# A gated cross-attention and expert block: the folded bias moved into feature 255 of the second norm

## What was changed

The expert weights are shifted so that feature 255 isn't needed: with a row's sum zero, `y @ w = y @ (w - w[255])`. Its place holds 1.0 in the norm and `expert_b` in the weights; `out_b` enters each second fold product by one more matmul with two rows, nonzero in row 255 of the result. GpSimd now scales and shifts a whole expert (four operations of 128x256 behind a small one) before ScalarE casts it, where it scaled a unit behind ScalarE's cast.

```diff
-            sp.wait_ge(bias_step, 4)
-            sp.wait_ge(c_ready, NT)
-            for h in range(2):
-                sp.dma_start(bias2[h:h + 1, :].rearrange("a (e o) -> a e o", e=NE),
-                             bias_hl[:, h, :]).then_inc(bias_spread, 16)
...
-            split_weight(KH, eb[:, :, :], eb_hi[:, :, :], eb_lo[:, :, :])
...
+            def weight_shift(e):
+                w = e % WS
+                pool.wait_ge(ew_loaded[w], 16 * (e // WS + 1))
+                nc.gpsimd.tensor_scalar(last_col[:, w, :], ew[:, w, :, D - 1], W_SCALE, None, ALU.mult).then_inc(col_ready, 1)
+                pool.wait_ge(col_ready, e + 1)
+                for c in range(KH):
+                    nc.gpsimd.tensor_scalar(ew[:, w, c, :], ew[:, w, c, :], W_SCALE, last_col[:, w, c:c + 1],
+                                            ALU.mult, ALU.subtract).then_inc(wT_scaled, 1)
...
             def weight_low(n):
                 unit = ew[:, n // KD % WS, :, n % KD * P:(n % KD + 1) * P]
                 pool.wait_ge(wT_hi_done, n + 1)
-                nc.gpsimd.tensor_scalar(unit, unit, W_SCALE, None, ALU.mult).then_inc(wT_scaled, 1)
-                pool.wait_ge(wT_scaled, n + 1)
                 nc.gpsimd.tensor_tensor(weights(n, 1), unit, weights(n, 0), ALU.subtract).then_inc(wT_lo_done, 1)
...
+            weight_shift(0)
             for n in range(NU):
+                if n % KD == KD - 1 and n + 1 < NU:
+                    weight_shift(n // KD + 1)
                 weight_low(n)
                 if n >= 3:
                     scatter(n - 3)
...
-            def weight_high(n, slot, k, uses):
-                act.wait_ge(ew_loaded[slot], 16 * uses)
+            def weight_high(n, slot, k, e):
+                unit = ew[:, slot, :, k * P:(k + 1) * P]
+                act.wait_ge(wT_scaled, KH * (e + 1))
                 if not below(n, WU):
                     act.wait_ge(c_ready, n - WU + 1)
-                nc.scalar.activation(weights(n, 0), ew[:, slot, :, k * P:(k + 1) * P], ACT.Copy,
-                                     scale=W_SCALE).then_inc(wT_hi_done, 1)
+                if k == KD - 1:
+                    nc.scalar.activation(unit[:, :, P - 1:P], eb[:, :, bass.ds(e, 1)], ACT.Copy, scale=W_SCALE).then_inc(wT_bias, 1)
+                    act.wait_ge(wT_bias, e + 1)
+                nc.scalar.activation(weights(n, 0), unit, ACT.Copy).then_inc(wT_hi_done, 1)
...
-            def folded_bias():   # four operations on 8x256, behind step 5
+            def out_bias():      # seven on 2x256 or smaller, in the same place: W_SCALE*out_b as ob_hl, ob_row
...
+            nc.vector.memset(y2[:, :, D - 1:D], 1.0).then_inc(one_ready, 1)
...
                 m = 0
+                if n % KD == KD - 1:
+                    nc.tensor.matmul(ps[:, FOLD_BANKS[n % 4], 0:O], ob_row[:, :], ob_hl[:, :], start=True, stop=False)
                 for c in range(KH):   # in fold_products
...
-            bias_products()
...
-            def slot_bias(s):
-                if s >= 2:
-                    pe.wait_ge(o_done, s - 1)
-                w = 2 * O if s < NP else O
-                nc.tensor.matmul(ps[:, O_BANKS[s % 2], 0:w], ones16[0:2, :], bias2[:, slot_columns(s)], start=True, stop=False)
-
             def slot_products(s):
                 w = 2 * O if s < NP else O
                 columns = slot_columns(s)
+                if s >= 2:
+                    pe.wait_ge(o_done, s - 1)
                 pe.wait_ge(zT_lo_done, s + 1)
```

More of the change, by code:

```diff
@@ L127, in bass_flamingo_gated_block @@
         srt_id = p_lo[:, :, :].rearrange("p j t -> p (j t)")[:, 0:NSL * ROW * 2].bitcast(I32).rearrange("p (s w) -> p s w", w=ROW)
-        bias2 = p_hi[0:2, 0, 0:NE * O]
         assert NSL * ROW * 2 <= (NF - KH) * T and NU - WU <= NT and NU == NT
@@ L137, in bass_flamingo_gated_block @@
         y2T = late[:, 4 * D:8 * D].bitcast(F16).rearrange("p (b s k t) -> p b s k t", b=4, s=2, k=KD)
-        bias_f = late[0:NE, 8 * D:9 * D]
-        bias_hl = late[0:NE, 9 * D:10 * D].bitcast(F16).rearrange("e (s o) -> e s o", s=2)
         rest = 10 * D
@@ L150, in bass_flamingo_gated_block @@
         eb = sb("eb", [P, KH, NE], F32)
-        eb_hi = sb("eb_hi", [P, KH, NE], F16)
-        eb_lo = sb("eb_lo", [P, KH, NE], F16)
-        ob = sb("ob", [NE, O], F32)
+        ob = sb("ob", [2, O], F32)
+        ob_hi = sb("ob_hi", [2, O], F16)
+        ob_hl = sb("ob_hl", [2, O], F16)
+        ob_row = sb("ob_row", [2, P], F16)
+        ob_turn = sb("ob_turn", [2, 1], F32)
+        last_col = sb("last_col", [P, WS, KH], F32)
         gw = sb("gw", [P, KD, NE], F32)
@@ L219, in bass_flamingo_gated_block @@
         ps = stack.enter_context(nc.psum_tensor("ps", [P, 8, BANK], F32))
-        C_BANKS, FOLD_BANKS, T_BANKS, G_BANK, R_BANK, BIAS_BANK = (7, 5), (2, 3, 4, 7), (6, 0), 1, 0, 4
+        C_BANKS, FOLD_BANKS, T_BANKS, G_BANK, R_BANK = (7, 5), (2, 3, 4, 7), (6, 0), 1, 0
         O_BANKS = (5, 1)
@@ L235, in bass_flamingo_gated_block @@
         slot_loaded = [sem(f"slot_loaded{s}") for s in range(NSL)]
-        ctx_loaded, small_loaded, ow_loaded, bias_loaded, bias_spread = sems(
-            "ctx_loaded small_loaded ow_loaded bias_loaded bias_spread")
+        ctx_loaded, small_loaded, ow_loaded, bias_loaded = sems(
+            "ctx_loaded small_loaded ow_loaded bias_loaded")
         sorted_out, padded, out_stored = sems("sorted_out padded out_stored")
@@ L249, in bass_flamingo_gated_block @@
         rz_ready, ctxn_done, ctxn_hi_done, ctxn_ready = sems("rz_ready ctxn_done ctxn_hi_done ctxn_ready")
-        bias_acc, bias_step, rest_ready = sems("bias_acc bias_step rest_ready")
-        wT_scaled, wT_hi_done, wT_lo_done, fold_ready, fold_hi_done, fold_lo_done = sems(
-            "wT_scaled wT_hi_done wT_lo_done fold_ready fold_hi_done fold_lo_done")
+        bias_step, one_ready, rest_ready = sems("bias_step one_ready rest_ready")
+        col_ready, wT_scaled, wT_bias, wT_hi_done, wT_lo_done, fold_ready, fold_hi_done, fold_lo_done = sems(
+            "col_ready wT_scaled wT_bias wT_hi_done wT_lo_done fold_ready fold_hi_done fold_lo_done")
         c_ready, x1_done, b6_done, b2_done, bsd_ready, brs_done, bnmr_ready = sems(
@@ L301, in _ @@
             sp.dma_start(ctx[0:REST, NF, :], ctx_rest).then_inc(ctx_loaded, 16)
-            sp.dma_start(ob[:, :], out_b.rearrange("(a o) -> a o", a=1).broadcast_to([NE, O])).then_inc(bias_loaded, 16)
+            sp.dma_start(ob[:, :], out_b.rearrange("(a o) -> a o", a=1).broadcast_to([2, O])).then_inc(bias_loaded, 16)
             sp.wait_ge(empty_ready, 2)
@@ L449, in _ @@
             pool.wait_ge(small_loaded, 80)
-            split_weight(KH, eb[:, :, :], eb_hi[:, :, :], eb_lo[:, :, :])
-            split_weight(KH + 1, gw[:, :, :], gw_hi[:, :, :], gw_lo[:, :, :])
+            split_weight(KH, gw[:, :, :], gw_hi[:, :, :], gw_lo[:, :, :])
             nc.gpsimd.tensor_scalar(gb[:, :], gb[:, :], W_SCALE, None, ALU.mult).then_inc(w_ready, 1)
@@ L591, in slot_norm @@
                     act.wait_ge(zT_ready, s - 3)
-                nc.scalar.activation(y2[:, s % 4, :], srt[:, s, 0:D], ACT.Identity, bias=srt[:, s, R_NMR:R_NMR + 1],
+                nc.scalar.activation(y2[:, s % 4, 0:D - 1], srt[:, s, 0:D - 1], ACT.Identity, bias=srt[:, s, R_NMR:R_NMR + 1],
                                      scale=srt[:, s, R_RS:R_RS + 1]).then_inc(z_act, 1)
@@ L611, in _ @@
             y2T_out(0, 0)
-            weight_high(0, 0, 0, 1)
-            weight_high(1, 0, 1, 1)
+            weight_high(0, 0, 0, 0)
+            weight_high(1, 0, 1, 0)
             step(2, 0)
@@ L620, in _ @@
                     step(4 * h + m, m % 2)
-                    weight_high(4 * h + m, m // KD, m % KD, h + 1)
+                    weight_high(4 * h + m, m // KD, m % KD, 2 * h + m // KD)
             act.wait_ge(gscale_ready, 3)
@@ L761, in fold_lo_part @@
                                                in1=fold_hi[:, k, w], op0=ALU.mult, op1=ALU.subtract).then_inc(fold_lo_done, 1)
-            def folded_bias():
-                dve.wait_ge(ctxn_done, NS)
-                dve.wait_ge(bias_acc, 1)
+            def out_bias():
                 dve.wait_ge(bias_loaded, 16)
-                nc.vector.scalar_tensor_tensor(out=bias_f, in0=ps[0:NE, BIAS_BANK, 0:O], scalar=C_UNSCALE, in1=ob[:, :],
-                                               op0=ALU.mult, op1=ALU.add).then_inc(bias_step, 1)
[L770 to L775, removed]
+                dve.wait_ge(consts_ready, 11 + NE + GROUP + 1)
+                nc.vector.tensor_scalar(ob[:, :], ob[:, :], W_SCALE, None, ALU.mult).then_inc(bias_step, 1)
+                nc.vector.tensor_scalar(ob_turn[:, :], lane[0:2, :], -2.0, 1.0, ALU.mult, ALU.add).then_inc(bias_step, 1)
+                nc.vector.memset(ob_row[:, :], 0.0).then_inc(bias_step, 1)
+                dve.wait_ge(bias_step, 3)
+                nc.vector.tensor_copy(ob_hi[:, :], ob[:, :]).then_inc(bias_step, 1)
```

(24 more changed lines are left out.)

## The program it belongs to

```
x   = x + tanh(g_xattn) * attention(ctx, layernorm(x))      # x: 2048 x 256, ctx: 1601 x 256
#     scores = ctx @ layernorm(x).T, softmax over the 2048 rows, then its transpose times ctx
y   = layernorm(x)                                          # the second norm
idx = argmax(y @ gate_w + gate_b)                           # one of 8 experts per row
sel = y @ expert_w[idx] + expert_b[idx]                     # 256 -> 512
x   = x + tanh(g_ffn) * (sel @ out_w + out_b)               # 512 -> 256
```

## Baseline

| what | us |
|---|---|
| median of 3 runs | 223.74 |
| the profiled execution, and its span | 223.69, 221.9 |
| PE (TensorE) busy | 204.5 (92%) |
| DVE (VectorE) / POOL (GpSimd) / ACT (ScalarE) busy | 162.5 / 155.3 / 113.3 |
| PE busy, 130 to 194 us (attention steps and fold products) | 64.00 of 64.00 |
| PE busy, 105 to 113 us | 7.47 of 8.00 |
| granted TensorE clock, mean | 0.995 of 2.4 GHz |

### Profiler output for the unedited kernel

How to read it: one execution, slowest core, us unless ns; L and a number is a source line. 1 busy time by engine, 2 the same in 40 slices (tenths; PEclk the granted TensorE clock), 3 DMA queues, 4 the chain that set the end, 5 groups by cost and what they waited for, 6 DMA issues and landing times.

```text
span 221.9 us, 5308 instructions
## 1 busy us (share of the span) xinstructions
PE 204.5 (92%) x1546; PEld 142.8 (64%) x1546; DVE 162.5 (73%) x521; ACT 113.3 (51%) x175; POOL 155.3 (70%) x202
## 2 busy tenths in 40 slices
PE   1989989999999999979999999999999999999960
PEld 1975434444434445858789889989998887556640
DVE  1699586989889989775977866767677876586740
ACT  2266595877778777836234343333435334345410
POOL 2357958989999776794968777888788800337773
PEclk9999999999999999999999999999999999999997
DMA  6999999990000230010023133130400224565221
GB/s 168 373 320 339 320 293 308 322 274 9 0 0 0 73 116 0 3 54 8 12 87 121 38 131 82 60 118 26 135 31 25 75 73 113 132 169 168 89 86 38
DMA packets 24180, 26.57 MB, mean 120 GB/s; under 512 B 2630, under 2 KB 22562, under 8 KB 24164
## 3 DMA queue, kind: packets, MB, share of 16 engines
q1 hardware_dynamic: 22212, 21.88, 33.6%
q0 software_dynamic: 1680, 4.22, 5.2%
q10 hardware_dynamic: 272, 0.26, 0.5%
HBM read 12.65 MB, written 13.76 MB: 119 GB/s over the span
## 4 chain that ended last, share of the span: by engine, by line
PE 65%; DVE 12%; POOL 10%; ACT 4%; issue 4%; DMA 2%; POOLq 1%; DVEq 0%; SPq 0%; ACTq 0%
PE ps L1124 21%; PE ps L1041 20%; PE ps L1100 9%; PE ps L1250 6%; PE ps L1228 2%; DVE smax L724 2%; POOL p_lo L393 2%; DMA xr<-in_x_dram 2%; POOL cT_hi L389 2%; ACT prob L539 2%; PE ps L1241 2%; PE ps L1134 1%; PE ps L1028 1%; DVE stat L658 1%; POOL ow_lo L433 1%
## 5 line engine op out<-in xcount | busy, mean ns | idle before, releaser
L1124 PE MATMUL ps<-cT_hi,p_hi 128*128 128x256 f16 x208 | 56.2, 273 | 1.8 <-POOL cT_lo L466 1.6
L1124 PE MATMUL ps<-cT_hi,p_lo 128*128 128x256 f16 x194 | 52.8, 272 | 0.0
L1124 PE MATMUL ps<-cT_lo,p_hi 128*128 128x256 f16 x194 | 52.8, 272 | 0.0
L495 POOL DMA_INDIRECT out_dram<-p_lo x19 | 18.9, 993 | 22.4 <-DVE p_lo L952 17.2
L539 ACT ACTIVATE prob<-ps,nbias 128x2048 f32<-128x2048 f32 (+1 forms) x13 | 25.6, 1968 | 16.2 <-DVE nbias L727 12.7
L474 POOL TENSOR_SCALAR stage<-stage 128x512 f32<-128x512 f32 x16 | 23.8, 1489 | 13.2 <-ACT p_hi L561 8.5
L724 DVE TENSOR_REDUCE smax<-ps 128x2048 f32 (+2 forms) x12 | 27.5, 2291 | 5.2 <-PE ps L1041 5.1
L1041 PE MATMUL ps<-yT_hi,cT_hi 128*128 128x512 f16 (+1 forms) x104 | 28.7, 379 | 1.4 <-ACT prob L539 1.0
L1041 PE MATMUL ps<-yT_hi,cT_lo 128*128 128x512 f16 (+1 forms) x104 | 28.7, 379 | 0.0
L1041 PE MATMUL ps<-yT_lo,cT_hi 128*128 128x512 f16 (+1 forms) x104 | 28.6, 379 | 0.0
L542 ACT ACTIVATE p_hi<-prob 128x2048 f32 (+2 forms) x13 | 24.8, 1911 | 1.3
(11 more groups left out here) (178 smaller groups left out, 454.4 us busy)
## 6 DMA issues: line engine op xcount, KB each, us to landing
sorted_rows<-empty SPq DMA_DIRECT2D x4, 2201.5 KB, 21.3
stage<-in_L_ffn_expert_w_t_dram SPq DMA_DIRECT2D x8, 512.0 KB, 4.1
p_lo<-sorted_rows SPq DMA_DIRECT2D x19, 129.5 KB, 2.2
xr<-in_x_dram SPq DMA_DIRECT2D x3, 512.0 KB, 6.5
ctx<-in_ctx_dram SPq DMA_DIRECT2D x1, 1536.0 KB
stage<-in_ctx_t_dram SPq DMA_DIRECT2D x1, 768.0 KB, 8.6
stage<-in_ctx_t_dram SPq DMA_DIRECT2D x1, 577.0 KB, 9.5
xr<-in_x_dram SPq DMA_DIRECT2D x2, 256.0 KB, 4.1
```

The costliest lines, as they stand in the source:

```text
L495: nc.gpsimd.indirect_dma_start(out_rows, bass.IndirectOffsetOnAxis(ap=srt_id[:, s, R_ID:R_ID + 1], axis=0), srt[:, s, 0:D], None, bounds_c ...
L1124: ins = nc.tensor.matmul(ps[:, C_BANKS[b], 0:D], left[0:right.shape[0], j, bass.ds(i * P, P)], right, start=j == 0 and m == 0, stop=j == N ...
```

## A guess before measuring

TensorE was taken to bound the kernel from the first attention step through the fold products, then GpSimd's output scatters. The terms -0.8 - 1.0 + 1.7 + 1.3 + 0.2 summed to +1.4 us, 225.1 us, range 223.3 to 226.7.

## On the chip

Run time went up by 4.2%.

The changed kernel takes 233.31 us (median of 4 runs, 233.25 to 233.36) against 223.86 us before: ratio 1.042 (95% interval 1.040 to 1.044), 9.5 us slower. Predicted were 225.1 us, 223.3 to 226.7.

A forecast was written before the change was run, and what follows sets the result against it.

The forecast's parts named there:

- The shift was priced at 3.2 us an expert: Start of the attention: shifting the whole first expert on GpSimd takes about 3.2 us from 101.3, at 1.49 us for 512 elements.
- Later shifts were said to fit into GpSimd's idle time: Attention, experts after the second: their shifts on GpSimd fit into its idle time, with no time added.
- The delay at the start of the attention, 1.3 us: ScalarE's casts wait for the first expert's shift and delay the root at 105.15; second expert repeats it partly: +1.3 us.
- Removing the bias products was said to give and cost nothing: Ahead of the attention: the 12 bias products and the bias DMA lie in waits of others, so removal changes nothing.
- 0.8 us gained in the softmax: GpSimd's split of the expert bias leaves the chain, 1.0 us long; TensorE idles about as long there: 0.8 us gained.
- +1.7 us for eight two-row matmuls: Fold products: eight get a matmul with two rows, at 0.21 us each, adding 1.7 us.
- -1.0 us for three in the slots: Between fold products: three middle bias matmuls go, at 0.32 us each, gaining 1.0 us.
- The last 15 bias matmuls go without gain: Last 15 slots: bias matmuls of 0.21 us go without gain, since GpSimd's scatters at 1.29 us a slot set the end.
- 0.2 us for VectorE's longer work on the output bias: VectorE's bias work gets longer and adds 0.2 us.
- The range's upper end, 226.7 us: Whole kernel: the slowest time in the predicted range, 223.3 to 226.7 us; slower than before was given 0.63.
- The other side, 222.6 us: Whole kernel: shifts run faster and two-row matmuls cost 0.11 us, so only gains stay: 222.6 us; any faster result had 0.13.

## Review

### Why the prediction was wrong

The change was forecast to cost 1.4 us and cost 9.5 (233.31 us against 223.86, ratio 1.042, interval 1.040 to 1.044). The main cause is the shift of the expert weights on GpSimd, put ahead of ScalarE's cast in a form that is slow: with the shift left out, GpSimd scaling a unit behind ScalarE's cast as before, and all else of the change in place, the kernel took 226.7 us, so the shift makes 6.6 us. With the same shift written as an addition of the negated column, nothing else changed, it took 229.0 us, so 4.3 us of them are the subtracting form's.

- *The shift was priced at 3.2 us an expert, from the old scale's 1.49 us for 512 elements.* This step failed first. Each of its four operations of 128x256 took 1.14 us, 4.5 us in all. In one kernel with four forms side by side, times an immediate minus a per-partition value took 1.15 us, plus the same value 0.48, two per-partition operands 0.55 and an immediate alone 0.85. The Trainium skill, GPSIMD Engine Reference, section 3.1 (elementwise), gives about 1.8 cycles an element at 1.2 GHz as the best case, an estimate of 0.38 us for 256. The adding form came near it here, at 0.48 us, the subtracting one took three times as much, and the measurement decides.
- *Later shifts were said to fit into GpSimd's idle time.* This step failed most in microseconds. The loop that the shift closes was not summed. With two buffers and the shift ahead of the low part that frees one, load 4.1, column 0.3, shift 4.5 and low part 1.15 us follow each other: 10.2 us an expert in the trace, while TensorE needs 9.1 for its two steps. Five laps from 117.57 to 168.54 us took 10.2 us each, 1.1 too many. TensorE waited 5.5 us in all for the gate's and the transposes' inputs, 1.7 of them at 113.98 us, ahead of these laps. Of the 6.9 us that the attention took longer than with the shift left out (75.7 against 68.8 in the traces), 4.5 came behind 119 us. With the operations cut to 0.85 us by leaving the subtraction out the loop went under 9.1 us, and the kernel took 227.7 us. Moving the shift behind the low part did take the load out of the loop, but gave a longer one of 12.5 us through ScalarE's two casts, and 248.8 us.
- *The delay at the start of the attention, 1.3 us.* The mechanism was right: ScalarE's casts, waiting for the shift, held up its square root for the third tile's second norm. The term was mis-sized. That root came at 107.4 us instead of 105.15, but with the shift left out it came at 106.5 as well, behind the low clock, so 0.9 us of the 2.3 is the shift's. The second expert's shift held ScalarE for another 3.9 us, and the fifth root came at 118.85 us against 116.46 with the shift left out: 2.4 us for the start, not 1.3.
- *Removing the bias products was said to give and cost nothing.* It failed on the cost. They filled part of TensorE's wait for the last context tile. Without them it lasted 3.1 us instead of 1.6, and behind it the granted clock was 0.58 over four microseconds, most of them at 1.2 GHz, with 24 matmuls done instead of 37. Twelve unread products put into that place of the kernel with the adding form brought 1.00 back in its trace, and the median went from 229.0 to 227.4 us. The two traced executions took the same, 228.2 us, since what was gained at the start was lost to longer laps later.
- *0.8 us gained in the softmax by GpSimd's split of the expert bias leaving.* Mis-sized: the attention's first product behind that wait started at 97.71 instead of 97.99 us, 0.3 us earlier. The chain of before had run over GpSimd there, the one of after runs over TensorE's score products.
- *The fold products, +1.7 us for eight two-row matmuls and -1.0 us for three in the slots.* The direction was right, net +0.7. The added ones were mis-sized: a two-row matmul among others costs 0.32 us (0.21 to the next and 0.1 around it), the price that the prediction itself took for those removed, and eight cost 2.6 us. The three in the slots gave back 0.42 each, 1.3 in all. With the shift left out the stretch took 29.35 us against 28.2, +1.2. In the kernel after it was +2.2, as waits left from the attention reached into it.
- *The last 15 bias matmuls go without gain.* Right: from ScalarE's copy of the fifth slot's transposes to the end it took 27.7 us before and after, at 1.29 us a scatter, though TensorE's turn of a slot fell from 1.23 to 0.91 us.
- *0.2 us for VectorE's longer work on the output bias.* About right: TensorE's one wait for a transpose of the second norm was 0.5 us with the shift left out against 0.2 before.
- *The range's upper end, 226.7 us*, left no room for a loop. The terms priced apart from the shift were forecast at +0.1 us in sum; the kernel without the shift, which has only them, took 226.7 us, +3.0. *The other side, 222.6 us*, doesn't follow from its own terms: -0.8 - 1.0 + 8 x 0.11 is -0.9 us, which is 222.8, and it lies below the range stated.

Open: of the 6.6 us of the shift, 2.2 remain with the adding form (2.8 in the attention of the two traces). Its trace shows a VectorE operation of 8 elements that takes 1.13 us instead of 0.23 twice while GpSimd's low part runs. The laps of two steps in which that happens take 10.1 us, the one between them 9.07, which accounts for about 2.0 us; no run took the collision away. It also fits that multiplying by an immediate alone, with a longer shift of 3.3 us, gave a shorter time, 227.7 us against 229.0: in its trace no such held operation starts behind 120 us.

### What to carry to other kernels

When work moves ahead of a consumer on a busy engine, write down the loop from the load to what frees its buffer and sum it, since an engine with idle time can still be the slowest loop. Take the duration of an elementwise operation on GpSimd from a row of the same operations and operand kinds; a subtraction may be worth writing as an addition of the negated value. Before cheap matmuls in front of a wait are removed, look at the granted clock behind it. When work on GpSimd moves in time, look for small VectorE operations that grow beside it.

### What was not expected of the hardware

- On GpSimd, of operations on 128x256 float32 in place, the one that does less can take longer: an immediate alone 0.85 us, an immediate and a per-partition addition 0.48, the subtraction 1.15, all within one kernel and over eight repeats each.
- TensorE's clock fell to 1.2 GHz behind a wait of 3.1 us and not behind one of 1.6 us in the same place. It isn't certain in each run: behind 3.1 us the granted clock over the next four microseconds was 0.50 to 0.68 in five traces and 1.00 in the one with the four forms side by side; behind 1.6 us it was 1.00 in both traces.
- A VectorE operation of 128x8 took 1.13 us and ended with a GpSimd operation of 1.17 us that ran beside it. The Trainium skill, SBUF — State Buffer, section "SBUF: two separate sides", says that the two engines share a pair of ports which one holds for its whole instruction while the other fully blocks, if the VectorE operation is in a 2-port mode or has two SBUF inputs. The trace agrees on the end, with 135.37 + 1.13 = 136.50 against 135.30 + 1.17 = 136.47; which of the two conditions the operation met is not shown here. The kernel before has one too: a 128x1 operation at 105.67 us took 1.15 us instead of 0.16.
- A matmul with two rows cost 0.32 us in a row of full ones of 0.11 us.
